# Causal attention: the value products of a head issued in six bursts instead of ten

### What does this kernel compute?

```python
scores = jnp.einsum('bhqd,bhkd->bhqk', Q, K) / SCALE
scores = scores + jnp.einsum('bhqd,qkd->bhqk', Q, rel_k) / SCALE   # rel_k = pek[clipped distance]
scores = jnp.where(causal[None, None], scores, -jnp.inf)
attn = jax.nn.softmax(scores, axis=-1)
out = jnp.einsum('bhqk,bhkd->bhqd', attn, V)
out = out + jnp.einsum('bhqk,qkd->bhqd', attn, rel_v)              # rel_v = pev[clipped distance]
```

### What does the change do?

One table is changed. For each of the four groups of a head it holds where parts 0 to 3 of its products end.

```diff
-WEIGH_ENDS = ((0, 0, 0, 0, 6), (0, 0, 0, 4, 10), (0, 4, 8, 8, 14), (0, 4, 8, 14, 18))
+WEIGH_ENDS = ((0, 0, 0, 0, 6), (0, 0, 0, 0, 10), (0, 0, 8, 8, 14), (0, 0, 8, 8, 18))
```

### Where does the old version spend its time?

The page is one execution under the profiler, slowest core; times in us unless marked ns, Lnnn a source line. Parts: engine busy times, 40 slices in busy tenths (PEclk is TensorE's granted clock), DMA queues, the critical chain, the costliest instruction groups (busy, mean ns, idle before and its releaser), DMA issues. The chain is left out here.

```text
span 2684.1 us, 55921 instructions
## 1 busy us (share of the span) xinstructions
PE 2417.5 (90%) x17316; PEld 1417.5 (53%) x17316; DVE 1752.9 (65%) x5647; ACT 1560.0 (58%) x3230; POOL 105.8 (4%) x110
## 2 busy tenths in 40 slices
PE   7679799799979589999999999999999999699998
PEld 4345455476655344545454554545545454367676
DVE  6457687222217478888898888889888898422221
ACT  3345465233324267777877778777777877433332
POOL 2300000000003200000000000000000000000000
PEclk9878898899989789999999999999999999899999
DMA  5696862511116689999999999999999998621100
GB/s 178 191 167 134 156 119 63 136 48 47 32 51 179 167 248 268 272 272 280 267 275 270 274 276 265 274 268 277 273 272 274 265 274 260 170 66 40 47 16 16
DMA packets 472879, 498.22 MB, mean 186 GB/s; under 512 B 115972, under 2 KB 432824, under 8 KB 472760
## 3 DMA queue, kind: packets, MB, share of 16 engines
q1 hardware_dynamic: 472760, 496.64, 67.4%
HBM read 276.27 MB, written 220.21 MB: 185 GB/s over the span
## 5 line engine op out<-in xcount | busy, mean ns | idle before, releaser
L1620 DVE TENSOR_REDUCE ca_top<-ca_ps 128x1 f32<-128x512 f32 (+3 forms) x896 | 501.3, 583 | 36.5 <-PE ca_ps L1801 33.0
L1736 ACT ACTIVATE ca_pt<-ca_ps 128x512 f32<-128x512 f32 (+3 forms) x896 | 430.0, 527 | 40.1 <-PE ca_ps L1832 32.8
L1801 PE MATMUL ca_ps<-ca_ks,ca_qs 96*128 96x512 bf16 (+3 forms) x1408 | 413.4, 337 | 41.5 <-DVE ca_top L1636 23.2
L1881 PE MATMUL ca_ps_o<-ca_pt,ca_vh 128*17 128x512 f32 (+3 forms) x2560 | 380.7, 533 | 1.2 <-issue 0.3
L1747 ACT ACTIVATE ca_p<-ca_p,ca_negtop 128x384 f32<-128x384 f32 (+2 forms) x512 | 309.6, 605 | 34.9 <-DVE ca_negtop L1641 34.0
L1636 DVE CUSTOM_DVE_ANT_0 ca_p<-ca_ps,ca_bias 128x384 f32<-128x384 f32 (+2 forms) x512 | 270.3, 528 | 26.1 <-issue 25.6
L1810 PE MATMUL ca_ps<-ca_ident,ca_p 128*128 128x128 f32 x1440 | 246.6, 277 | 20.9 <-ACT ca_p L1747 11.2
L1832 PE MATMUL ca_ps<-ca_qs,ca_ks 99*128 99x512 bf16 (+3 forms) x896 | 263.3, 341 | 0.6 <-ACT ca_qs L1708 0.4
L1801 PEld LDWEIGHTS ca_ps<-ca_ks,ca_qs 96*128 96x128 bf16 x1408 | 132.6, 98 | 163.8 <-DVE ca_top L1636 42.0
L1708 ACT ACTIVATE ca_r_sb<-ca_ps 128x512 f32<-128x512 f32 x256 | 152.8, 598 | 106.7 <-PE ca_ps L1777 104.7
L1708 ACT ACTIVATE ca_wt<-ca_ps 128x512 f32<-128x512 f32 x192 | 115.5, 601 | 154.1 <-PE ca_ps L1788 151.8
(11 more groups left out here) (212 smaller groups left out, 3765.1 us busy)
## 6 DMA issues: line engine op xcount, KB each, us to landing
ca_bias<-bias_rows SPq DMA_DIRECT2D x256, 384.0 KB, 4.4
prob_rows<-ca_p SPq DMA_DIRECT2D x256, 384.0 KB, 4.5
bias_rows<-ca_r_sb SPq DMA_DIRECT2D x256, 256.0 KB, 4.4
ca_w<-prob_rows SPq DMA_DIRECT2D x256, 256.0 KB, 4.0
qk_a<-pa_parts SPq DMA_DIRECT2D x32, 384.0 KB, 2.6
qk_b<-pb_parts SPq DMA_DIRECT2D x32, 384.0 KB, 2.7
wa_vh<-v_a SPq DMA_DIRECT2D x16, 544.0 KB, 13.9
wa_ks<-qk_a SPq DMA_DIRECT2D x8, 864.0 KB, 17.5
```

The lines of the kernel that those rows point to most:

```text
L1620: nc.vector.tensor_reduce(top[:, m % 2, c:c + 1], ps[:, bank, 0:far[c][1]], AX.X, ALU.max)\
L1736: nc.scalar.activation(pt[:, PT_AT[g % GPH] + b, q0:GROUP], ps[:, bank, q0:GROUP], ACT.Exp)\
L1801: nc.tensor.matmul(ps[:, bank, 0:keys], qs[0:STACK, k, i * P:(i + 1) * P], ks[0:STACK, k, k0:k0 + keys], start=True, stop=True).then_inc(b ...
L1881: done = nc.tensor.matmul(ps_o[strip * CT:strip * CT + DV, q0:GROUP], left, right[:, q0:GROUP], start=strip not in strips[:n], stop=strip ...
```

### What were the times without the change?

| | |
|---|---|
| time, median of 3 runs | 2679.5 us (2679.22 to 2686.71) |
| profiled execution, its own time | 2685.86 us |
| profiled execution, its span | 2684.1 us |
| TensorE busy (PE) | 2417.5 us, 90% |
| VectorE busy (DVE) | 1752.9 us, 65% |
| ScalarE busy (ACT) | 1560.0 us, 58% |

### What was predicted before the run?

The prediction took TensorE to bound the causal stage: 14 us saved by merging bursts, less about 5 us of new waits, leaves 9 us, so 2671 us, in a range of 2656 to 2690 us.

### Did it help?

The edit cost 1.4% of the run time.

The kernel became slower. Its time is 2718.99 us (median of 4 runs, 2718.43 to 2721.06) against 2680.4 us of the kernel before (4 runs): 38.6 us more, a ratio of 1.0141 with a 95% interval of 1.0123 to 1.0158. The profiled execution took 2718.43 us, its span is 2716.6 us, at the same mean granted clock (0.959 and 0.958).

A forecast was written before the change was run, and what follows sets the result against it.

The forecast's parts named there:

- A merged burst is shorter: Causal stage, value products: each joint removed saves filling and draining, 0.1 to 0.14 us, about 0.45 us per head, 14 us over 32 heads.
- TensorE bounds the causal stage: Causal stage: TensorE busy 287.95 us of 300, waiting little, 33 us in 1250 us, for VectorE to read score banks.
- a third of the gain: After emptied steps 15, 5 and 7: TensorE reaches the next banks earlier and waits, doubled bursts can drain VectorE's queue; about 5 us lost.
- The way to the other side: Doubled bursts: VectorE starves, TensorE then waits 0.3 us more per burst; 38 us less 14 saved, about 2704 us; slower 0.21.

### Why was the prediction wrong?

The forecast was 2671 us, 9 us faster; the kernel took 2718.99 us, 38.6 us more than before. (A step n of a head issues the scores of its unit n and, at its end, some value products; the change leaves steps 15, 1, 5 and 7 without products and issues them with those of steps 0, 2, 6 and 8.)

**The main cause.** Two of the four joins took value products out of steps in which TensorE would have waited for VectorE anyway, and put them into steps in which it does not wait. In step 1 VectorE has to finish a chain of small operations that ends with its copy of the spread maxima, and TensorE cannot start the transposed scores of the far key blocks in step 2 before that. The four products of step 1 ran in this time for nothing: with them left out the kernel took 2682.02 us against 2682.06. Moved behind the far blocks of step 2 they cost 24.6 us, measured with this join alone. In step 5 VectorE is late with reading banks in the same way, and the join of steps 5 and 6 alone cost 16.1 us. The two make 40.7 us of a loss of 38.6. Without the join of steps 15 and 0 the change cost 37.7 us, as good as the same; the join of steps 7 and 8 was not run alone, and its steps are 0.14 us a head shorter in the trace.

**What was right.** A merged burst is shorter: 1.84 us for eight products where two of four took 1.96, and 2.06 for ten where 2.19 was the sum. Only the burst of step 0 took 2.37 us in every second head. On the average of both heads that is about 0.35 us a head or 11 us, where the forecast had 14.

**The step that failed** was the first: "TensorE bounds the causal stage", taken from its busy time of 287.95 us in 300. That is a mean over sixteen steps of different kinds. TensorE's recorded waits, 33 us in 1250 us, were small because the products filled the time in which it would have waited; they told how much of it was left open, not how much was covered. The forecast did see that TensorE would reach the banks earlier in the steps behind the emptied ones and wait there. But it named steps 15, 5 and 7 for this and not step 1, the dearest, and it put a third of the gain on it without a row that gave the size. So the price of the uncovered time was not 5 us but about 50 us (38.6 lost and 11 saved). This is a difference of times and not a sum of waits: those that the profile lists for TensorE between 1000 and 2250 us grew from 43.9 to 59.2 us only. What would have shown it is VectorE's timeline of steps 15 to 2 before: TensorE's far blocks of step 2 start 0.06 us after the copy of the spread maxima ends, and the four products of step 1 are already done by then.

**The way to the other side** that the forecast named had the right sign (2704 us, from 38 us of new waits less the 14 saved) and half the right reason. It had VectorE starve in each doubled burst and TensorE wait after it. VectorE does starve; its timeline after shows it behind the burst of step 6:

```profile
1520.10 0.56 DVE L1414 COPY ca_pt<-ca_ps 128x384 f32<-128x384 f32 x1 [1.34 <-PE ca_ps L1810]
```

But TensorE does not wait for it afterwards: steps 3 and 9, behind the doubled bursts of steps 2 and 8, take the same time as before within 0.04 us (1.92 and 1.92 us, 1.84 and 1.88 us). TensorE's new waits lie ahead of a doubled burst, 0.52 us at the far blocks of step 2 and 0.31 us in step 6, and each is there with its one join alone. Starvation cost time only where steps 5 and 6 were joined one step earlier, at the end of step 5: VectorE was idle for 1.15 us, TensorE waited for it in step 9, and the kernel took 6 us more.

**What stays open.** Leaving out the four products of step 2 gave 18.4 us where their time on the path, 0.98 us a head, would be 31. In the trace step 2 is shorter by all of it, and later waits for loads take a part back, 9.3 us where it was 3.5; that execution was the fastest of four, and what the others lost beyond it was not traced. Nor was what holds the burst of step 0 in every second head.

### What carries over to other kernels?

An engine that is busy 96% of a stage need not be on the path in all of it: here work that stood in front of a wait was free, and the same work behind the wait was paid. Before moving work by a step, look in the trace for what the engine does next and when the operand of that next thing is ready; if it is ready only just in time, the work to be moved may be filling a wait that the waits view does not list. To learn what a piece of work costs where it stands, leave it out: the four products at the end of step 1 were worth 0 us, the four at the end of the next step 18.

### What was not expected of the hardware?

Nothing of the hardware as such. What surprised is how exactly VectorE's order is kept: from its first reduction of step 15 to its copy in step 1 it took 7.84 us in the head read in both traces, although TensorE came from the start of step 15 to that of step 1 in 6.00 us before (1530.73 to 1536.73) and in 6.89 us after (1539.33 to 1546.22).
